# Causal attention inside a fused layer: score masks for the diagonal key tiles packed two to a bank, and the mask of the row maxima moved into VectorE's maximum

## What was changed

The diagonal key tiles of a J are no longer one unit each. Tiles 1 and 7, 2 and 6, 3 and 5 share one bank (448+64, 384+128, 320+192 columns), get one mask product of 2 x 64 columns, and one exponential of 512 columns; tiles 0 and 4 stay alone. A head has 68 units in place of 80. They are no longer spread two to a step: a step gets a number in proportion to the width of its chunk of maxima plus 160. In the maxima part the mask products are gone. For the last chunk of each query tile VectorE runs a tensor_tensor_reduce, which adds a mask from SBUF to the scores, takes the row maximum, and writes the sums (bf16, unused) to SBUF. The mask tiles grow to 1024 columns and 2 x 64 columns.

```diff
--- before.py
+++ after.py
@@ -70,18 +70,44 @@
     return out
 
 
+def _units():
+
+
+    out = []
+    for J in range(4):
+        out += [(J, ((kt, 0, 0),)) for kt in range(8 * J)]
+        out.append((J, ((8 * J, 0, 0),)))
+        for i in (1, 2, 3):
+            small = 8 - i
+            out.append((J, ((8 * J + small, 64 * small, 0), (8 * J + i, 64 * i, 64 * i))))
+        out.append((J, ((8 * J + 4, 256, 256),)))
+    return out
+
+
 P1 = _maxima()
-P2 = [(J, kt) for J in range(4) for kt in range(8 * J + 8)]
+P2 = _units()
 NP1, NP2 = len(P1), len(P2)
 LAG = NP1 + 4
 STEPS = NP1 * H + LAG
 NPT = 8
-LAST_OF_J = [P2.index((J, 8 * J + 7)) for J in range(4)]
-
-
-def columns(J, kt):
-
-    return max(0, 64 * (kt - 8 * J))
+LAST_OF_J = [max(i for i, u in enumerate(P2) if u[0] == J) for J in range(4)]
+FIRST_OF_J = [min(i for i, u in enumerate(P2) if u[0] == J) for J in range(4)]
+
+
+def _spread():
+
+    work = [width + 160 for _, _, _, width in P1]
+    return [NP2 * sum(work[:st]) // sum(work) for st in range(NP1 + 1)]
+
+
+AT = _spread()
+
+
+def last_chunk(j, k0, width):
+    return k0 + width == 256 * (j + 1)
+
+
+LAST_CHUNK = [i for i, (j, _, k0, width) in enumerate(P1) if last_chunk(j, k0, width)]
 
 
 NRING = 8
@@ -166,8 +192,8 @@
     K_scr = scratch("K_scr", [8, 128, T], BF16)
     Q_scr = scratch("Q_scr", [8, 128, NT], BF16)
     s_scr = scratch("s_scr", [1, 128], F32)
-    mask1_in = inp("mask1_in", [128, 256], BF16)
-    mask2_in = inp("mask2_in", [128, 64], BF16)
+    mask1_in = inp("mask1_in", [128, 1024], BF16)
+    mask2_in = inp("mask2_in", [128, 2, 64], BF16)
     biasrows = inp("biasrows", [H, 4, T], BF16)
     qinit = inp("qinit", [4, NT], BF16)
     sum_scr = scratch("sum_scr", [8, 2, NT], F32)
@@ -219,8 +245,9 @@
     Rb_t = at("Rb_t", 120 * KB, [128, NT], F32)
     y_sb = at("y_sb", 128 * KB, [128, 8, NT], BF16)
     yst = [at(f"yst{i}", (192 + 2 * i) * KB, [128, 512], F32) for i in range(3)]
-    m1_sb = at("m1_sb", 198 * KB, [128, 256], BF16)
-    m2_sb = at("m2_sb", 198 * KB + 512, [128, 64], BF16)
+    m1_sb = at("m1_sb", 204 * KB, [128, 1024], BF16)
+    m2_sb = at("m2_sb", 198 * KB + 384, [128, 2, 64], BF16)
+    mdump = [at(f"mdump{i}", (184 + 2 * i) * KB, [128, 1024], BF16) for i in range(2)]
     Mparts = at("Mparts", 198 * KB + 640, [128, 16, 4], F32)
     M16 = at("M16", 198 * KB + 896, [128, 16], BF16)
     mrow = at("mrow", 198 * KB + 928, [16, 128], BF16)
@@ -402,36 +429,43 @@
         e.wait_ge(kq_ev, kq_done(NQKV))
 
         def pv(h, i):
-            J, kt = P2[i]
+            J, tiles = P2[i]
             ti = NP2 * h + i
             e.wait_ge(pt_ok, ti + 1)
-            if kt == 0 and 4 * h + J > 0:
+            if i == FIRST_OF_J[J] and 4 * h + J > 0:
                 e.wait_ge(y_ev, 4 * h + J)
-            q0 = columns(J, kt)
-            w = V_all[:, kt, h // 2, 0:65] if h % 2 == 0 else V_all[:, kt, h // 2, 32:160]
             m = 65 if h % 2 == 0 else 128
-            e.matmul(bank(7, p1=m, off=q0, n=512 - q0), w, PT[ti % NPT][:, q0:512],
-                     start=(kt == 0), stop=(kt == 8 * J + 7)).then_inc(pv_mm, 1)
+            for kt, q0, at0 in tiles:
+                w = V_all[:, kt, h // 2, 0:65] if h % 2 == 0 else V_all[:, kt, h // 2, 32:160]
+                mm = e.matmul(bank(7, p1=m, off=q0, n=512 - q0), w,
+                              PT[ti % NPT][:, at0:at0 + 512 - q0], start=(kt == 0),
+                              stop=(i in LAST_OF_J and kt == tiles[-1][0]))
+            mm.then_inc(pv_mm, 1)
 
         for g in range(STEPS + 1):
             if LAG <= g < STEPS:
                 h, st = (g - LAG) // NP1, (g - LAG) % NP1
                 if st == 0:
                     e.wait_ge(head_in[h % 3], 80 * (h // 3 + 1))
-                for i in (2 * st, 2 * st + 1):
-                    J, kt = P2[i]
+                for i in range(AT[st], AT[st + 1]):
+                    J, tiles = P2[i]
                     ti = NP2 * h + i
                     b = 4 + ti % 3
-                    q0 = columns(J, kt)
-                    masked = kt >= 8 * J
+                    masked = tiles[0][0] >= 8 * J
                     if ti >= 3:
                         e.wait_ge(pt_ok, ti - 2)
-                    mm = e.matmul(bank(b, off=q0, n=512 - q0),
-                                  Kh[h % 3][0:68, 128 * kt:128 * kt + 128],
-                                  Qh[h % 3][0:68, 512 * J + q0:512 * J + 512],
-                                  start=True, stop=not masked)
-                    if masked:
-                        mm = e.matmul(bank(b, off=q0, n=64), id_bf[:], m2_sb[:],
+                    for kt, q0, at0 in tiles:
+                        mm = e.matmul(bank(b, off=at0, n=512 - q0),
+                                      Kh[h % 3][0:68, 128 * kt:128 * kt + 128],
+                                      Qh[h % 3][0:68, 512 * J + q0:512 * J + 512],
+                                      start=(kt == tiles[0][0]), stop=not masked)
+                    if masked and len(tiles) == 2:
+                        gap = tiles[1][2]
+                        out = psum[0:128, 512 * b:512 * b + 2 * gap].rearrange(
+                            "p (u s) -> p u s", s=gap)[:, :, 0:64]
+                        mm = e.matmul(out, id_bf[:], m2_sb[:], start=False, stop=True)
+                    elif masked:
+                        mm = e.matmul(bank(b, off=tiles[0][2], n=64), id_bf[:], m2_sb[:, 0],
                                       start=False, stop=True)
                     mm.then_inc(st_mm, 1)
             if g % NP1 == 1 and 1 <= g // NP1 <= H:
@@ -454,21 +488,16 @@
                     e.wait_ge(p1_red, g - 1)
                 if st == 3 and h > 0:
                     e.wait_ge(mrow_ok, h)
-                last = k0 + width == 256 * (j + 1)
                 for off in range(0, width, 512):
                     n = min(512, width - off)
-                    masked = last and off + n == width
                     mm = e.matmul(bank(b + off // 512, n=n), Qh[h % 3][0:68, 128 * j:128 * j + 128],
                                   Kh[h % 3][0:68, k0 + off:k0 + off + n],
-                                  start=True, stop=not masked)
-                    if masked:
-                        mm = e.matmul(bank(b + off // 512, off=n - 256, n=256), id_bf[:],
-                                      m1_sb[:], start=False, stop=True)
+                                  start=True, stop=True)
                 mm.then_inc(p1_mm, 1)
             if g > LAG:
                 h, st = (g - 1 - LAG) // NP1, (g - 1 - LAG) % NP1
-                pv(h, 2 * st)
-                pv(h, 2 * st + 1)
+                for i in range(AT[st], AT[st + 1]):
+                    pv(h, i)
 
         def project(t, pairs):
             for nh in range(2):
@@ -643,10 +672,9 @@
                 e.copy(mrow[:], psum_bf[0:16, 1024 * 3:1024 * 3 + 128]).then_inc(mrow_ok, 1)
             if LAG <= g < STEPS:
                 h, st = (g - LAG) // NP1, (g - LAG) % NP1
-                for i in (2 * st, 2 * st + 1):
-                    J, kt = P2[i]
+                for i in range(AT[st], AT[st + 1]):
                     ti = NP2 * h + i
-                    q0 = columns(J, kt)
+                    q0 = P2[i][1][0][2]
                     e.wait_ge(st_mm, ti + 1)
                     if ti >= NPT:
                         e.wait_ge(pv_mm, ti - NPT + 1)
@@ -654,10 +682,11 @@
                                  ACT.Exp).then_inc(pt_ok, 1)
             if g > LAG:
                 h, st = (g - 1 - LAG) // NP1, (g - 1 - LAG) % NP1
-                if h < H and 2 * st + 1 in LAST_OF_J:
-                    J = LAST_OF_J.index(2 * st + 1)
+                done = [J for J in range(4) if AT[st] <= LAST_OF_J[J] < AT[st + 1]]
+                if h < H and done:
+                    J = done[0]
                     n = 4 * h + J
-                    e.wait_ge(pv_mm, NP2 * h + 2 * st + 2)
+                    e.wait_ge(pv_mm, NP2 * h + LAST_OF_J[J] + 1)
                     if n >= 3:
                         e.wait_ge(yc_ok, n - 2)
                         e.wait_ge(sum_st[n % 3], 16 * (n // 3))
@@ -852,8 +881,19 @@
                 if st == 0 and h > 0:
                     e.wait_ge(m_ok, h)
                 e.wait_ge(p1_mm, g + 1)
-                e.reduce_max(Mparts[:, j, chn:chn + 1], bank(2 * (g % 2), n=width),
-                             axis=AX.X).then_inc(p1_red, 1)
+                if last_chunk(j, k0, width):
+                    if 16 * h + j >= 2:
+                        before = 16 * h + j - 2
+                        e.wait_ge(p1_red, NP1 * (before // 16) + LAST_CHUNK[before % 16] + 1)
+                    e.tensor_tensor_reduce(out=mdump[j % 2][:, 0:width],
+                                           in0=bank(2 * (g % 2), n=width),
+                                           in1=m1_sb[:, 1024 - width:1024], scale=1.0,
+                                           scalar=NEG, op0=ALU.add, op1=ALU.max,
```

(7 more changed lines are left out.)

## The computation

```python
# x: (4, 4096, 1024); H = 16 heads of D = 64
x = layernorm(x + attn(x))
x = layernorm(x + ffn(x))

def attn(x):
    q, k, v = split(x @ W_attn + b_attn)          # per head: (T, 64)
    att = einsum('bqhd,bkhd->bhqk', q, k) / sqrt(D) / temperature
    bias = where(pos_k <= pos_q, slope[h] * (pos_k - pos_q), -inf)
    w = softmax(att + bias)
    return (w @ v) @ W_proj + b_proj

def ffn(x):                                        # ternary weights, 4096 hidden
    h = silu(x @ w1.T * s1) * (x @ w2.T * s2)
    h = gelu(h @ h1.T * s1h); h = gelu(h @ h2.T * s2h)
    return h @ w3.T * s3
```

## Baseline

| what | value |
|---|---|
| median of 3 runs | 3586.49 us (3582.4 to 3667.54) |
| the profiled execution, its own time | 3585.91 us |
| its span on the slowest core (core 6) | 3584.4 us |
| spans of the 8 cores | 3573.4 to 3584.4 us |
| TensorE busy, whole span | 3376.1 us (94%) |
| VectorE busy, whole span | 1643.9 us (46%) |
| ScalarE busy, whole span | 1130.2 us (32%) |
| VectorE reductions of the maxima (L855) | 640 of mean 1062 ns, 665.5 us |
| ScalarE exponentials (L653) | 1280 of mean 521 ns, 597.4 us |
| attention on the slowest core | about 304 to 1160 us |

### One profiled run, no edit

One profiled execution on the slowest core, in us unless ns is written; L12 is line 12 of the kernel. 1 busy time (PEld: TensorE's weight loads), 2 busy tenths in 40 slices (PEclk: granted clock), 3 DMA queues, 4 the chain that ended last, 5 costly groups with the idle time before them and its releaser, 6 DMA issues.

```text
span 3584.4 us, 49971 instructions; the slowest of 8 cores (3573.4 to 3584.4 us)
## 1 busy us (share of the span) xinstructions
PE 3376.1 (94%) x16124; PEld 1568.6 (44%) x16400; DVE 1643.9 (46%) x2141; ACT 1130.2 (32%) x2127; POOL 408.7 (11%) x659
## 2 busy tenths in 40 slices
PE   7998999999998659999999999999999999999996
PEld 3442455545554324444443444444444444444442
DVE  2106788888882424444443333215444444233313
ACT  1230677787777421111111111102111111111101
POOL 1000011111012411000000000111100000000010
PEclk9997899999999879999999999999999999999998
DMA  9622011111102364355567545775445566645581
GB/s 162 116 71 64 11 33 32 27 29 33 32 12 53 133 133 77 60 106 102 111 117 168 95 87 94 151 127 119 78 74 100 113 116 134 137 88 95 99 164 53
DMA packets 153498, 322.94 MB, mean 90 GB/s; under 512 B 22307, under 2 KB 82724, under 8 KB 150628
## 3 DMA queue, kind: packets, MB, share of 16 engines
q0 software_dynamic: 89456, 214.86, 36.3%
q1 hardware_dynamic: 63796, 104.86, 9.4%
HBM read 473.75 MB, written 51.38 MB: 147 GB/s over the span
## 4 chain that ended last, share of the span: by engine, by line
PE 88%; DMA 5%; DVE 2%; issue 2%; ACT 1%; POOL 1%; SPq 1%; DVEq 0%; ACTq 0%; POOLq 0%
PE ps L533 40%; PE ps L554 12%; PE ps L399 7%; PE ps L461 7%; PE ps L413 7%; PE ps L429 7%; PE ps L614 6%; DMA Tb<-T_scr 2%; DMA xo_t<-x_own 1%; DMA xb<-x_blk 1%; DMA x2fm_scr<-fm_stage 1%; DVE Mparts L855 1%; SPq L1295 1%; PE ps L465 1%; POOL xs_t L1178 1%
## 5 line engine op out<-in xcount | busy, mean ns | idle before, releaser
L533 PE MATMUL ps<-Tb,ring 128*128 128x512 bf16 x4013 | 906.1, 381 | 25.8 <-DMA Tb<-T_scr 18.2
L855 DVE TENSOR_REDUCE Mparts<-ps 128x1 f32<-128x1024 f32 (+3 forms) x640 | 665.5, 1062 | 127.9 <-PE ps L461 79.5
L653 ACT ACTIVATE PT<-ps 128x512 bf16<-128x512 f32 (+7 forms) x1280 | 597.4, 521 | 161.6 <-PE ps L429 76.2
L533 PEld LDWEIGHTS ps<-Tb,ring 128*128 128x128 bf16 x4096 | 401.6, 98 | 510.4 <-issue 32.3
L554 PE MATMUL ps<-x2fm_p,ring 128*128 128x512 bf16 x2007 | 441.8, 380 | 3.3 <-DVE zb L954 0.9
L461 PE MATMUL ps<-Kh,Qh 68*128 68x512 bf16 (+1 forms) x1152 | 356.4, 384 | 16.0 <-DVE Mparts L855 10.6
L429 PE MATMUL ps<-Qh,Kh 68*128 68x512 bf16 (+7 forms) x1280 | 357.0, 346 | 3.6 <-ACT PT L653 2.4
L413 PE MATMUL ps<-PT,V_all 128*65 128x512 bf16 (+8 forms) x1241 | 330.6, 344 | 17.7 <-ACT yst L665 13.3
L533 PE MATMUL ps<-Rb,ring 128*128 128x512 bf16 x1506 | 340.1, 379 | 1.6
L533 PE MATMUL ps<-Ra,ring 128*128 128x512 bf16 x1505 | 339.8, 379 | 1.6
L1064 DVE TENSOR_TENSOR u_t<-ps,p_t 128x512 f32<-128x512 f32 x64 | 44.3, 692 | 588.0 <-ACT p_t L757 588.0
(11 more groups left out here) (135 smaller groups left out, 2629.5 us busy)
## 6 DMA issues: line engine op xcount, KB each, us to landing
ring<-h1q POOLq DMA_DIRECT2D x128, 512.0 KB, 6.6
ring<-h2q POOLq DMA_DIRECT2D x128, 512.0 KB, 5.9
ring<-w1q POOLq DMA_DIRECT2D x64, 256.0 KB, 3.9
ring<-w2q POOLq DMA_DIRECT2D x64, 256.0 KB, 4.7
ring<-w3T POOLq DMA_DIRECT2D x32, 512.0 KB, 16.6
T_scr<-tst SPq DMA_DIRECT2D x30, 512.0 KB, 5.3
Tb<-T_scr SPq DMA_DIRECT2D x8, 1920.0 KB, 27.3
K_scr<-kst SPq DMA_DIRECT2D x16, 512.0 KB, 6.8
```

What stands on the lines that cost most here:

```text
L533: mm = e.matmul(bank(b), w[:, c, :], xT[:, c, :], start=(first and c == 0), stop=(c == 15), skip_group_check=not first)
L653: e.activation(PT[ti % NPT][:, q0:512], bank(4 + ti % 3, off=q0, n=512 - q0), ACT.Exp).then_inc(pt_ok, 1)
L855: e.reduce_max(Mparts[:, j, chn:chn + 1], bank(2 * (g % 2), n=width), axis=AX.X).then_inc(p1_red, 1)
```

## Timing with the edit

New time over old: 0.9972, so close to no change.

| | before | after |
|---|---|---|
| median | 3584.38 us (9 runs) | 3574.84 us (9 runs) |
| ratio, with its 95% interval | | 0.9972 (0.996 to 0.9984) |
| profiled execution, its own time | 3585.91 us | 3576.44 us |
| its span, slowest core | 3584.4 us | 3574.9 us |

The kernel became 0.28% faster, about 10 us. The forecast was 3544 us, 43 us under the time before that it started from: the direction is right, the size is about a quarter of it. Some runs of either kernel are longer (up to 4017 us) because the cores of one half of the chip, or of both, run at a lower granted clock; the ratio compares the other runs alone.

The account below looks back on a forecast made before the run. TensorE bounds attention before, VectorE after: a head falls 2.7 us to 45.8; sixteen heads give 43 us, plus 2 in the last head, less 2 at the start, 43 us: 3544 us, range 3518 to 3586.

Parts of the forecast that it names:

- the mask products of the maxima cost it 1.7 us a head: TensorE in attention: sixteen mask products of the maxima removed per head, 0.11 us each from start to start, 1.7 us.
- the masked maximum costs VectorE no more than 83 ns extra: VectorE's maxima in attention: 83 ns added for each of 16 masked maxima per head, 1.3 us.
- The rival, a fused operation at half the rate: VectorE's add and maximum at half rate on 10240 columns: 54.7 us a head, 3686 us; slower by over 2% 0.07.
- VectorE needs 44.0 us a head and becomes the bound: Attention after the change: VectorE needs 42.7 + 1.3 = 44.0 us a head and bounds, almost level with TensorE.
- a head before takes 48.5 us: Steady attention before: 169 VectorE instructions in 200 us, at 41 a head, give 48.5 us a head.
- 42.9 us a head after the change: TensorE in attention after the change: 42.9 us a head by columns, 512 taking 0.213 us.
- the new spread gives wide chunks 1.95 units: Attention steps: wide chunks get 1.95 units and narrow ones fewer, where every step had two.
- handoffs and the V bank's copy cost 1 to 2.5 us a head: Attention: handoff over two bank pairs and the V bank's copy add 1 to 2.5 us, making 45.8 us a head.
- the gain counts for sixteen heads: Attention: 2.7 us less a head over sixteen heads gives 43 us.
- the 2 us set aside for VectorE's extra work there: Start of attention, where VectorE alone is the bound: 2 us taken off the gain.
- fewer exponentials were to give 2 us: ScalarE in the last head, where it bounds: twelve exponentials fewer per head save some 2 us once.
- packing saves almost nothing on TensorE: Packed pairs on TensorE: they keep the masked columns of the 64-column masks, so they save almost nothing.

## Afterwards

### Why the prediction had the direction right and the size wrong

The change made the kernel 0.28% faster (ratio 0.9972, interval 0.996 to 0.9984), 3574.84 us against 3584.38; the forecast was 43 us. The main cause of the measured outcome: TensorE stays the bound of attention, and all that the change takes off it is the 16 mask products of the maxima, 1.7 us of 49.36 us a head. Of these a steady head gains 1.16 us, and not the forecast 2.7, mostly because the new spread of the units costs 0.85 us of waits a head against an even one, where the forecast counted on it to balance the engines. Thirteen steady heads so gain 15.1 us, and the second head gives 6.6 us of it back at TensorE's lower clock.

In what follows a unit is one bank of scores, of one or two key tiles, that ScalarE exponentiates at once; a chunk is up to 1024 columns of scores that VectorE reduces to row maxima; the V bank collects the products with V and is copied out by ScalarE four times a head. The chain of waits is the work of 500 to 1100 us followed back from its end, at each step to what released it; a handoff is one engine waiting for another to free or fill a bank. The waits of a head are its measured length less what TensorE's columns need at 0.215 us for 512, as the traces show them.

- **That TensorE bounds attention and that the mask products of the maxima cost it 1.7 us a head: right.** TensorE held 94.5% of the chain of waits before and 85.4% after. But with these products removed and VectorE's masked maximum in their place, and nothing else changed, a head went only from 49.36 to 48.67 us.
- **That the masked maximum costs VectorE no more than 83 ns extra: right, and too careful.** 1024 columns took 1221 ns against 1223 for the plain reduction, and the accumulator read of 83 ns started together with the next reduction. From start to start the masked maximum took 1.15 us, the plain one 1.13 to 1.14. The rival, a fused operation at half the rate, did not come.
- **That VectorE needs 44.0 us a head and becomes the bound: wrong.** The sum added durations (1223 ns), where start to start a chunk takes 1.14 us. By that, and 0.34, 0.60 and 0.88 us for the masked chunks of 256, 512 and 768 columns, VectorE needs 24 x 1.14 + 4 x (1.15 + 0.88 + 0.60 + 0.34), 39.2 us, and a short reduction of the parts. VectorE held only 4.1% of the chain of waits in the changed kernel.
- **That a head before takes 48.5 us: wrong by 0.9.** It was read out of 169 VectorE instructions in 200 us at 41 a head, but two of the 169 were reciprocals outside the 41, and the stretch did not hold whole heads. From the start of a head's maxima to the next head's it is 49.36 us.
- **TensorE's own need was a little off.** The forecast took 42.9 us a head after the change; all columns with the remaining masks, 104448 at 0.215 us for 512, make 43.9 us.
- **That the new spread gives wide chunks 1.95 units and so balances the two engines: wrong, and the largest single miss.** The units are counted out by the width of a chunk four places away from the one that is computed beside them: two of the 1024-column chunks have no unit and three of the 256-column ones have two. With the units spread evenly and all else kept, a head took 47.35 us in place of 48.20, and the ratio was 0.9938 (0.992 to 0.9955). TensorE's waits for the copy of the V bank fell from 0.88 to 0.34 us a head by this. A spread that goes by the chunk beside it gave 47.60 us, more than the even one: that pacing by widths gains anything was not shown.
- **That handoffs and the V bank's copy cost 1 to 2.5 us a head beyond the engine that bounds: too small.** Before, the waits were 49.36 less 45.6, 3.8 us. After, they are 48.20 less 43.9, 4.3 us, and 3.5 with the even spread. The change of the maxima alone moved them from 3.8 to 4.8 us: 1.0 of the 1.7 us that it freed turned into waits.
- **That the gain counts for sixteen heads: wrong.** The first head has no units beside it and stayed at 48.5 us, so the 2 us set aside for VectorE's extra work there were not needed; the last head's weights, where fewer exponentials were to give 2 us, took 0.4 us longer; and the second head got slower. TensorE's clock stayed at 1.2 GHz for 71.7 to 102.4 us by core, against 54.6 to 75.1 before, and the second head took 61.0 us in place of 54.4. This is 6.6 us that the forecast did not have, and 10.5 us between the slowest cores. Each part of the change by itself lengthened this stretch: from a mean of 62.3 us to 76.4 with the change of the maxima alone and to 81.9 with the packing and its spread alone, against 81.1 with both. With the mask products kept on TensorE in the first two heads, half of the cores rose as early as before (54.6 to 58.0 us) and the others did not (71.7 to 119.5); with them in the first head alone, none did. So an early rise goes with these products around the start of the second head, and something else delays other cores. What that is stays open, with one profiled execution of each kernel.
- **That packing saves almost nothing on TensorE, relieves a ScalarE that is not the bound, and gains by its spread: the first is right, the last the wrong way round.** The mask columns did stay. But spread evenly, the packed units brought a head from 48.67 us (maxima's change alone) to 47.35: 12 units fewer are worth 1.32 us, almost twice the 0.69 us of the mask products, and the forecast priced them at nothing outside the last head. With the given spread the packing is worth 0.49 us alone, 48.87 against 49.36 us. Whether the gain comes from fewer exponentials, from fewer mask products or from fewer handoffs was not separated.

What stays open is why the even spread still leaves 3.5 us of waits a head. Its chain of waits shows VectorE with 15.7%, although VectorE has 4 to 5 us less work a head than TensorE; the handoff over two pairs of banks may be the reason, but no run changed it.

### What to carry to other kernels

Sum an engine's need from start-to-start times, not from durations, and compare the sum with the measured period of the loop: the difference (3.8 us a head here) is what the coupling costs, and it is the first estimate of what stays after the change. When work of one stage is paced by the sizes in another, write down which piece really runs beside which: here a lag of four steps turned a balancing scheme into something worse than an even split, and the even split is the first thing to measure against. Merging small units can pay although it takes no column off the engine that bounds. The first pieces of a stage need their own lines in the sum: the second head took 56.5 to 61.9 us in all seven altered kernels against 54.4 before, with TensorE's rise to the full clock falling into it, and that took back a good part of what the steady heads gained.

### What the runs showed of the hardware

- TensorE stayed at a granted clock of 0.50 through slices in which it was busy for 9.8 to 10.0 of 10 us, within stretches at the lower clock of 102.4 us, and of 133.1 us in the kernel with the packing alone. In that kernel the length of the stretch differed by up to 78 us between cores that run the same program (54.6 to 133.1 us).
- The two-input masked maximum out of PSUM, with a bf16 mask in SBUF, went at the rate of the plain reduction (1221 against 1223 ns for 1024 columns), and its accumulator read of 83 ns started together with the next reduction.
- Plain reductions of 1024 columns that followed each other at once started 1.13 to 1.14 us apart, at a duration of 1.22 us each.
